# Feed-forward chunks multiplied inside the cross-attention stage, and a last chunk of 192 columns

### What is the reference?

```python
x = x + self_attention(layernorm(x))
x = x + cross_attention(layernorm(x), ctx)
# feed-forward, INTER = 2752
def fake_quant(t, axis):
    s = jnp.maximum(jnp.max(jnp.abs(t), axis=axis, keepdims=True) / QMAX, 1e-08)
    return jnp.clip(jnp.round(t / s), -QMAX - 1.0, QMAX) * s
def qlinear(x, w):
    return jnp.einsum('bsh,oh->bso', fake_quant(x, -1), fake_quant(w, 1))
h = silu(qlinear(n, w_gate)) * qlinear(n, w_up)     # n = layernorm(x)
x = x + qlinear(h, w_down)
```

### Which lines change?

In the cross stage TensorE multiplies the first tile's first two chunks (gate and up) after the last tile's projection and ahead of its turn. Their accumulators, input and scales are reserved for both stages and loaded in the cross stage; the order in which the cross stage's buffers lie is changed for it, and the probability buffers' rows get 376 instead of 375 places. In the feed-forward stage the second tile's first two chunks come ahead of the first tile's turn. The last chunk has 192 columns, two rows of 96, and the rounded row's padding is set once. The cross stage's last stores are awaited in the feed-forward stage, and its square root stands ahead of the last copies.

```diff
@@ cross stage, sync engine
-                if s == HEADS + 19:
+                if s == HEADS + 4:
+                    sp.wait_ge(turnp_done, HEADS - 2 * QUADS)
+                    ffn.load_late(sp, 2, 3)
+                if s == HEADS + TURN_LAG:
+                    sp.wait_ge(turnp_done, HEADS)
+                    ffn.load_late(sp, 3, 4)
+                if s == HEADS + MIX_AT:
                     sp.wait_ge(mixed_done, HEADS // QUARTER)
-                    ffn.load_late(sp, 2, CHUNKS)
-            for i in range(2):
-                sp.wait_ge(sum_stored[i], 16 * (TILES // 2))
-            sp.wait_ge(xq_stored, 16 * TILES)
+                    sp.wait_ge(projected, 2 * (TILES - 2))
+                    sp.wait_ge(xq_stored, 16)
+                    ffn.load_first(sp, xqT)
+                    ffn.load_late(sp, 4, CHUNKS)
@@ cross stage, scalar engine
+                    if s == begin[-1] + 48 and half == 0:
+                        act.wait_ge(stats_done, TILES)
+                        act.activation(root[:, 0, :], stats[:, :, 1], ACT.Sqrt, bias=eps[:, 0:1]).then_inc(rooted, 1)
...
-            act.wait_ge(stats_done, TILES)
-            act.activation(root[:, 0, :], stats[:, :, 1], ACT.Sqrt, bias=eps[:, 0:1]).then_inc(rooted, 1)
@@ cross stage, tensor engine
+            def inner_ahead():
+                pe.wait_ge(ffn.xq_in[At(0, 0)], 16)
+                pe.wait_ge(bias_done, HEADS)
+                for c in range(AHEAD):
+                    pe.wait_ge(ffn.inner_in[c], 16)
+                    ffn.multiply(pe, ffn.xq, At(0, c), c)
...
+                if s == begin[-1] + 2 * HALF_AT:
+                    inner_ahead()
                 t = tile_at(s, TURN_X)
@@ sizes
+AHEAD = 2
+CHUNK_WIDTHS = [min(HALF, INTER - c * HALF) for c in range(CHUNKS)]
@@ FeedForwardWeights
+    def load_first(self, sp, xqT):
+        sp.dma_start(self.xq[:, :, :].rearrange("p k n -> p (k n)"), xqT[0, :, :]).then_inc(self.xq_in[At(0, 0)], 16)
+        for c in range(AHEAD):
+            for dst, row in zip(self.scales, (0, ROWS)):
+                self.load_scale(sp, dst, c * HALF, row, c, self.scale_in[c])
+
+    def multiply(self, pe, rows, u, c):
+        weights, row = (self.early[c], 0) if c < EARLY else (self.late, (c - EARLY) * CHUNK_ROWS)
+        for w, acc in enumerate((self.gate_acc[u.i], self.up_acc[u.i])):
+            for k in range(KC):
+                ins = pe.matmul(acc[:, 0:CHUNK_WIDTHS[c]], rows[:, k, :], weights[:, row:row + CHUNK_SIZES[c], w, k, 0:CHUNK_WIDTHS[c] // CHUNK_SIZES[c]],
+                                start=k == 0, stop=k == KC - 1)
+        ins.then_inc(self.multiplied[u], 1)
@@ feed-forward stage, sync engine
-            load_xq(At(0, 0))
-            for c in range(CHUNKS):
+            for c in range(AHEAD, CHUNKS):
...
             load_x(At(0, 0))
             load_x(At(0, 1))
+            for i in range(2):
+                sp.wait_ge(weights.sum_stored[i], 16 * (TILES // 2))
+            sp.wait_ge(weights.xq_stored, 16 * TILES)
@@ feed-forward stage, tensor engine
             def body(at, first, last):
-                inner(at, first)
-                if not first:
+                inner(at, range(AHEAD if at.t < 2 else 0, CHUNKS))
+                if first:
+                    inner(at + 1, range(AHEAD))
+                else:
                     down(at - 1)
                 turn(at)
@@ cross stage, buffers
-        prob = [mem(f"x_prob{i}", [S, QUADS, S2], F32) for i in range(RING)]
+        prob = ahead.prob
```

More of the change, by code:

```diff
@@ L496, in load_first @@
         self.load_att(sp, At(0, 1))
+RING = 4
 class CrossAhead:
@@ L514, in __init__ @@
             self.k_in = [mem(f"x_k{i}", [3 * DH, QUADS, S2P], F32R) for i in range(2)]
+            prob = [mem(f"x_prob{i}", [S, QUADS, S2P], F32) for i in range(RING)]
+            self.prob = [ring[:, :, 0:S2] for ring in prob]
             self.v_in = [mem(f"x_v{i}", [SC, CH, KV], F32) for i in range(2)]
-        self.size = ffn.size + 4 * P + 2 * P + S2P + 4 * 2 * (QUADS * HPG * S + QUADS * S2P + CH * KV)
+        self.size = ffn.size + 4 * P + 2 * P + S2P + 4 * 2 * (QUADS * HPG * S + QUADS * S2P + CH * KV) + 4 * RING * QUADS * S2P
         self.fixed_in = sem("x_fixed_in")
@@ L1457, in fused_cross_block @@
     HEADS = B * H
-    RING = 4
     LEAD = 2
@@ L1509, in fused_cross_block @@
         q_in, k_in, v_in = ahead.q_in, ahead.k_in, ahead.v_in
-        prob = [mem(f"x_prob{i}", [S, QUADS, S2], F32) for i in range(RING)]
+        prob = ahead.prob
         probT = [mem(f"x_probT{i}", [SC, CH, QUADS, 2, S], F32) for i in range(2)]
         hide = mem("x_hide", [S, S2], F32)
+        att_high, att_rest = [None] * ATT, [None] * ATT
+        for i in reversed(range(ATT)):
+            att_high[i] = mem(f"x_att{i}_high", [P, KC, P], F32R)
+            att_rest[i] = mem(f"x_att{i}_rest", [P, KC, P], F32R)
         eps = mem("x_eps", [P, 1], F32)
@@ L1523, in fused_cross_block @@
         split.job(woT, wo[0], wo_raw, wo_rest, pieces=2)
-        att_high = [mem(f"x_att{i}_high", [P, KC, P], F32R) for i in range(ATT)]
-        att_rest = [mem(f"x_att{i}_rest", [P, KC, P], F32R) for i in range(ATT)]
         xsum = [mem(f"x_sum{i}", [P, D], F32) for i in range(2)]
@@ L1540, in fused_cross_block @@
         score = [psum(f"x_score{i}", [P, HALF]) for i in range(SCORES)]
+        mixed = psum("x_mixed", [P, QUADS, P])
         with ExitStack() as given_up:
@@ L1544, in fused_cross_block @@
         turned_x = [psum(f"x_turned_x{i}", [P, KC, P], BF16) for i in range(TURNED)]
-        mixed = psum("x_mixed", [P, QUADS, P])
         acc = psum("x_acc", [P, HALF])
@@ L1560, in fused_cross_block @@
         whole_done, x_turned, x_taken = sem("x_whole_done"), sem("x_turned"), sem("x_taken")
-        sum_stored = [sem(f"x_sum_stored{i}") for i in range(2)]
-        xq_stored = sem("x_xq_stored")
+        sum_stored, xq_stored = ffn.sum_stored, ffn.xq_stored
         rooted, root_inverse, scale_ready = sem("x_rooted"), sem("x_root_inverse"), sem("x_scale_ready")
@@ L1909 @@
 EARLY = 1
+AHEAD = 2
 CHUNK_SIZES = [min(CHUNK_ROWS, ROWS - c * CHUNK_ROWS) for c in range(CHUNKS)]
+CHUNK_WIDTHS = [min(HALF, INTER - c * HALF) for c in range(CHUNKS)]
 def chunk_of(c):
-    return slice(c * HALF, c * HALF + CHUNK_SIZES[c] * P)
+    return slice(c * HALF, c * HALF + CHUNK_WIDTHS[c])
 class FeedForwardWeights:
@@ L1926, in __init__ @@
         self.inner_in = [sem(f"f_inner_in{c}") for c in range(CHUNKS)]
+        self.scale_in = [sem(f"f_scale_in{c}") for c in range(AHEAD)]
+        self.xq_in = Signal(sem, "f_xq_in", dma=True)
+        self.sum_stored = [sem(f"x_sum_stored{i}") for i in range(2)]
+        self.xq_stored = sem("x_xq_stored")
+        self.multiplied = Signal(sem, "f_multiplied")
         self.size = 4 * TILES + EARLY * CHUNK_ROWS * 2 * KC * P * 2
+        with ExitStack() as given_up:
+            _, psum = memory(nc, given_up)
+            self.gate_acc = [psum(f"f_gate_acc{i}", [P, HALF]) for i in range(2)]
+            self.up_acc = [psum(f"f_up_acc{i}", [P, HALF]) for i in range(2)]
     def allocate(self, mem):
@@ L1936, in allocate_early @@
             self.late = given_up.enter_context(self.nc.sbuf_tensor("f_gate_up_late", [P, late, 2, KC, P], BF16))
-        self.overlaid = self.size + 4 * P + 2 * P + S2P + late * 2 * KC * P * 2
+            self.scales = [given_up.enter_context(self.nc.sbuf_tensor(f"f_{name}_scale_first", [P, AHEAD * HALF], F32)) for name in ("gate", "up")]
+            self.xq = given_up.enter_context(self.nc.sbuf_tensor("f_xq0", [P, KC, P], BF16))
+        self.overlaid = self.size + 4 * P + 2 * P + S2P + late * 2 * KC * P * 2 + 2 * 4 * AHEAD * HALF + 2 * KC * P
     def load_chunk(self, sp, dst, start, c):
@@ L1942, in load_chunk, with load_scale, scales_count @@
                      self.gate_up[rows, :, :].rearrange("r p n -> p r n")).then_inc(self.inner_in[c], 16)
+    def load_scale(self, sp, dst, place, row, c, signal):
+        first = row + c * CHUNK_ROWS
+        if CHUNK_WIDTHS[c] == HALF:
+            src = self.scale_rows[first:first + CHUNK_ROWS, :].rearrange("r n -> (r n)").rearrange("(o n) -> o n", o=1)
+            sp.dma_start(dst[:, place:place + HALF], src.to_broadcast([P, HALF])).then_inc(signal, 16)
+            return
+        width = CHUNK_WIDTHS[c] // CHUNK_SIZES[c]
+        for n in range(CHUNK_SIZES[c]):
+            src = self.scale_rows[first + n:first + n + 1, 0:width]
+            sp.dma_start(dst[:, place + n * width:place + (n + 1) * width], src.to_broadcast([P, width])).then_inc(signal, 16)
+    def scales_count(self, c):
+        return 16 * 2 * (1 if CHUNK_WIDTHS[c] == HALF else CHUNK_SIZES[c])
+    def load_first(self, sp, xqT):
[10 more added lines that the diff above has]
+        ins.then_inc(self.multiplied[u], 1)
     def load_early(self, sp):
@@ L1958, in ffn_block @@
         mem("f_overlaid", [P, weights.overlaid], U8)
```

(65 more changed lines are left out.)

### What does the profiler show before the change?

The page is one execution under the profiler, slowest core; times in us unless marked ns, Lnnn a source line. Parts: engine busy times, 40 slices in busy tenths (PEclk is TensorE's granted clock), DMA queues, the critical chain, the costliest instruction groups (busy, mean ns, idle before and its releaser), DMA issues. The chain is left out here.

```text
span 2398.6 us, 42998 instructions
## 1 busy us (share of the span) xinstructions
PE 2296.1 (96%) x15597; PEld 1757.3 (73%) x15597; DVE 1484.0 (62%) x3724; ACT 1175.4 (49%) x3108; POOL 877.5 (37%) x890
## 2 busy tenths in 40 slices
PE   7999999989999999989999889999999969999998
PEld 6888888878888888868888667888788834444444
DVE  6987874335655666453232288898888745555554
ACT  4444444426555555641111189888988722222221
POOL 3666763214333333300000067655656512222221
PEclk9999999999999999989999979999999989999999
DMA  6766665673444444454343564545545380111110
GB/s 250 242 237 255 243 233 205 232 243 130 152 152 149 146 148 149 143 181 127 93 132 88 124 180 108 129 116 148 148 115 129 103 334 27 45 45 45 45 44 36
DMA packets 196563, 350.70 MB, mean 146 GB/s; under 512 B 85565, under 2 KB 133489, under 8 KB 193169
## 3 DMA queue, kind: packets, MB, share of 16 engines
q1 hardware_dynamic: 191824, 330.09, 43.5%
q10 hardware_dynamic: 4529, 17.85, 2.0%
HBM read 235.04 MB, written 112.86 MB: 145 GB/s over the span
## 5 line engine op out<-in xcount | busy, mean ns | idle before, releaser
L1636 ACT ACTIVATE x_prob<-x_prob,x_least 112x375 f32<-112x375 f32 x512 | 309.3, 607 | 45.8 <-DVE x_least L1717 44.5
L1697 POOL TENSOR_TENSOR x_prob<-x_prob,x_inverse 112x375 f32<-112x375 f32 x128 | 110.2, 861 | 558.8 <-DVE x_inverse L1722 558.8
L1717 DVE CUSTOM_DVE_ANT_0 x_prob<-x_score,x_hide 112x375 f32<-112x375 f32 x512 | 272.6, 543 | 42.7 <-issue 39.2
L1843 PEld LDWEIGHTS x_turned_p<-x_ident,x_prob 112*125 112x125 f32 x1536 | 245.5, 192 | 53.0 <-issue 9.1
L138 PE MATMUL a_acc<-a_w_high,a_x_high 128*128 128x512 f32 x672 | 267.2, 398 | 6.4 <-DVE a_w_rest L214 6.4
L959 ACT ACTIVATE s_prob<-s_biased,s_least 112x112 f32<-112x112 f32 x512 | 193.2, 379 | 155.1 <-DVE s_least L1066 152.5
L1843 PE MATMUL x_turned_p<-x_ident,x_prob 112*125 112x112 f32 x1536 | 253.9, 275 | 13.5 <-ACT x_probT L1630 7.3
L140 PE MATMUL a_acc<-a_w_high,a_x_rest 128*128 128x512 f32 x672 | 262.7, 391 | 0.0
L139 PE MATMUL a_acc<-a_w_rest,a_x_high 128*128 128x512 f32 x672 | 262.2, 390 | 0.0
L1024 POOL TENSOR_TENSOR s_scaled<-s_prob,s_inverse 112x448 f32<-112x448 f32 x128 | 136.4, 1065 | 307.1 <-PE s_turned_p L1149 254.6
L2126 POOL TENSOR_TENSOR f_h<-f_gated,f_upped 128x512 f32<-128x512 f32 x84 | 98.8, 1177 | 363.4 <-ACT f_gated L2108 362.0
(11 more groups left out here) (176 smaller groups left out, 5679.0 us busy)
## 6 DMA issues: line engine op xcount, KB each, us to landing
s_ctx<-in_ctxT SPq DMA_DIRECT2D x16, 1504.0 KB, 6.7
i_raw<-in_w_inner SPq DMA_DIRECT2D x22, 1024.0 KB, 8.0
x_q<-cross_q SPq DMA_DIRECT2D x96, 224.0 KB, 5.1
x_k<-cross_kT SPq DMA_DIRECT2D x96, 188.0 KB, 3.4
a_xin<-x_T SPq DMA_DIRECT2D x28, 512.0 KB, 4.2
cross_kT<-s_k2T SPq DMA_DIRECT2D x16, 752.0 KB
ffn_gate_up<-i_result ACTq DMA_DIRECT2D x22, 512.0 KB, 5.4
i_raw<-in_w_down SPq DMA_DIRECT2D x8, 1408.0 KB, 7.9
```

Source lines behind the costliest of these rows:

```text
L1636: act.activation(tile, tile, ACT.Exp, bias=least[u % RING][:, j:j + 1], scale=-1.0, accum_out=total[u % RING][:, j:j + 1]).then_inc(exp_do ...
L1717: dve.tensor_tensor_reduce(out=prob[u % RING][:, j, :], in0=score[h % SCORES][0:S, 0:S2], in1=hide[:, :], scale=-SCALE, scalar=-NEG, op0=A ...
L1843: ins = pe.transpose(turned_p[bank][0:SC, c, 0:S], prob[u % RING][:, j, c * SC:(c + 1) * SC], ident[0:S, 0:S])
```

### How fast was the old version?

| | |
|---|---|
| median of three runs | 2399.39 us |
| profiled execution, its own time | 2400.39 us |
| its span in the profile | 2398.6 us |
| TensorE busy (PE) | 2296.1 us, 96% |
| VectorE, ScalarE, GpSimd busy | 62%, 49%, 37% |
| mean granted TensorE clock | 0.981 of full speed |
| first matmul of the feed-forward stage | 1951.19 us |

### Faster or slower?

Change in run time: -0.89%.

The changed kernel takes 2376.31 us, the median of four runs (2375.42 to 2378.48); the kernel before, timed beside it, 2398.65 us (2397.38 to 2399.81). The ratio is 0.9911, with a 95% interval of 0.9896 to 0.9926, so the kernel became 22.3 us faster, by 0.9%. The profiled execution took 2375.44 us, with a span of 2373.7 us and a mean granted clock of 0.985 (before: 2398.6 us and 0.981).

A forecast was written before the change was run, and what follows sets the result against it. TensorE was taken to set the end where the change acts, so removed columns count in full. 18.7 us gained up to the first down product plus 5.2 us from the narrow chunk gave 23.9 us: 2375.5 us, range 2371 to 2383.

The forecast's parts named there:

- The idle time ahead of the last tile's turn: Cross stage's end: two chunks, 6.9 us, fill the 6.63 us hole; turn delayed about 0.3 us, given back by warm TensorE.
- The idle time ahead of the first tile's turn in the feed-forward stage: The second tile's two chunks, 6.9 us, cover the 6.46 us hole; the turn follows near 1969.3 and takes 2.1 us.
- a slow start: First tile's third chunk, after some 4 us idle: charged 3.60 and 2.31 us instead of 3.46.
- The first down product: After the four chunks left, ending near 1983.0 against 2001.68 before: 18.7 us gained.
- The narrow chunk: Last chunk, 192 of 256 columns: 0.87 us a group becomes 0.65, 0.43 us a tile, 5.2 us for twelve tiles.
- The store's wait: End of the cross stage: without this wait the next stage starts at about 1946.6 instead of 1948.5.
- The risk of the other side: Cross stage: probability rows of 1,504 bytes cost each of 512 heads 55 ns, 28 us, about 2403 us; slower: 0.03.
- the down weights: Feed-forward stage, smaller miss: landing after 1983 would cost 2 to 5 us, as would a longer cold stretch of TensorE.

### Why was the prediction right, and where it was not?

The prediction was 2375.5 us (2371 to 2383), 23.9 us less than before; measured are 2376.31 us, 22.3 us less by the runs taken side by side. The main cause of the gain is the one it named: TensorE sets the pace on both sides of the border between the cross and the feed-forward stage, and independent work was put into two of the three stretches in which it stood idle there (6.63, 7.21 and 6.46 us). From the end of the last projection to the first down product the traces have 65.4 us before and 47.0 after, 18.4 us of the gain. With one of the two fillings taken out, this stretch is 5.1 or 7.5 us longer; 0.9 us are columns of the first two tiles. The remaining 5 us or so lie mostly in the third idle time, between the last turn of the cross stage and the next matmul: the input is there already and the stage starts earlier. With the first tile's chunks back behind the turn and both of these kept, the next matmul starts 3.99 us after the turn begins, in the kernel before 8.25. Of these 4.3 us, 1.8 are the earlier start of the stage, and the load that no longer stands in the way took 2.62 us from issue to landing; no run took it back alone. Behind the first down product the narrower last chunk brings 5.1 us more.

- The idle time ahead of the last tile's turn (6.63 us) takes the first tile's two chunks, 6.9 us of work at full clock. It was predicted that the turn isn't held up by more than 0.3 us and gets a fast TensorE: the rounded row was ready at 1939.82, the turn began at 1940.00, and it took 0.61 us instead of 1.04. With these chunks left in the feed-forward stage the kernel took 2381.10 us, 4.8 us more.
- The idle time ahead of the first tile's turn in the feed-forward stage (6.46 us) takes the second tile's two chunks. With them behind the turn again the kernel took 2383.61 us, 7.3 us more, and its trace has 6.52 us of idle time back. That is more than the idle time itself, since the turn and the next group then run at a lower clock (0.50 and 0.56 granted, 1.00 in the changed kernel).
- The first tile's third chunk was charged a slow start, 3.60 and 2.31 us for its two groups, because TensorE still idles between the last turn and the first read of an accumulator. The chain of waits has 3.57 and 2.06 us, after an idle time of 4.72 us. The stretch around it has a granted clock of 0.50, the level of 1.2 GHz.
- The first down product was expected 46.7 us after the last projection ended, and came 47.0 us after it.
- The narrow chunk was sized at 0.43 us a tile. The groups of 192 columns start 0.66 us apart, those of 256 took 0.87, and the period went from 30.58 to 30.15 us. With the chunk wide again the period is 30.58 us; with the narrow chunk as the only part kept, the kernel was 5.7 us faster than before (ratio 0.9975, 0.9966 to 0.9984). The Trainium skill, page "TensorE: Matmul & The Clock Gate", section "Wait — 56ns, not 53.3ns?", puts the distance of matmuls at full clock at the columns over 2.4 GHz plus about 2.5 ns. By that page 192 columns would take 82.5 ns and eight such matmuls 0.66 us, an estimate; this trace agrees, with 0.66 us.

One step missed its reason, though not its size: "The stage ends without the store's wait, and I put the next stage at about 1946.6 instead of 1948.5", an earlier start by 1.9 us. The store's wait is half of the reason. Before, two chains ended together: the last store, awaited on the sync engine, and the square root with its table load on ScalarE (1.28 and 0.31 us) followed by two short operations on VectorE. From the last store's issue to the next stage's first load there are 3.39 us before and 1.61 after; with the stores alone put back there are 3.39, with the root alone put back 3.24, and with both 3.40. So a change that moved only the store's wait, as the prediction's sentence reads, would have gained about 0.15 us there (3.24 against 3.39). The size came out right because the change moved the square root too, which the prediction doesn't name as a reason; as far as its reasoning goes, that is luck.

The Trainium skill, page "ScalarE: Activation LUTs", section "What ACT_TABLE_LOAD costs", has about 1283 ns for the load and with a drain about 2.66 us for a switch. The load's row has 1.28 us here, but the whole is shorter: in the kernel with the square root put back behind the last copies the load starts at 1940.84 and the root at 1942.14, 1.30 us later. The measurement decides; with 2.66 us, an estimate by that page, the root's chain would have been the only one that holds the stage.

Two sizes in the spans stand in no term of the prediction, and partly cancel. The changed kernel's profiled execution reached the end of the last projection 3.1 us earlier, though the change touches no instruction of the stages before the cross stage, at whose first scores it already led by 3.4 us (1376.4 against 1379.8). And its last down product took 11.36 us instead of 9.67. Both go with the granted clock. From 1030 to 1040, 1050 to 1060 and 1060 to 1070 us it was 0.79, 0.91 and 0.92 before, and 0.94, 1.00 and 1.00 after; with TensorE's busy time of 10.00, 7.63 and 10.00 us that is 3.0 us of work, an estimate. The six kernels of the experiments, whose stages before the cross stage are the changed kernel's, reach the first scores between 1376.4 and 1378.7 us, so single executions with the same earlier stages differ by 2.3 us there, and most of this lead needs no cause in the change. The slow last product lies over a stretch with 0.66 and 0.50, after TensorE had idled 1.15 us. Of the eight profiled executions, the slow last product is in five (the changed kernel, and those without the chunks in the cross stage, with the second tile's chunks late, the stores early or the root late) and absent in three (the kernel before, the one with the wide chunk, the one with only the narrow chunk). Why that is so was not tried and stays open. It is worth 1.7 us in a trace, and may be part of why putting the wide chunk back cost 3.7 us in the times and not 5.9.

The risk of the other side, longer rows of the probability buffers slowing the 512 heads, did not occur: ScalarE's exponentials took 605 ns against 607, VectorE's score pass 543 in both. Nor did the down weights arrive too late: no wait for them stands ahead of the first down product.

### What carries over to other kernels?

At the border of two stages, read the idle times of the engine that sets the pace, and look on the far side for work whose inputs exist already: here two chunks of the next stage and two of the next tile filled two holes of 6.5 us, at the price of an accumulator layout and a few loads shared by both stages. Loading the next stage's first input in the present one shortens the wait at its start as well. Before moving a wait at the end of a stage, look for a second chain that ends at the same moment, as moving one alone gains next to nothing (0.15 us here for the store's wait). A hole costs more than its length where the clock falls in it (7.3 us for one of 6.5), and padding that an engine at its limit streams through is worth its columns on every tile.

### What did the runs show of the hardware?

The granted clock falls in an idle time of 4.7 us, but matmuls behind it are not slow for equally long in each execution. The first group behind it took 3.57 us in the changed kernel and with the wide chunk back, and 3.03 with the second tile's chunks late; the second group took 2.27, 3.10 and 2.48. Near the end, after the same 1.15 us of idle time, the last down product ran at full clock in three executions and for a part at half clock in five:

```profile
2355.00:2357.00 2.00, 2.00 (x8) 0.66 0.64 262
2357.00:2359.00 2.00, 2.00 (x6) 0.50 0.00 0
2359.00:2361.00 2.00, 2.00 (x10) 0.99 0.00 0
```

These are stretches of the changed kernel, with columns as above. TensorE was busy throughout these stretches, and the clock was lower in the first and half in the second nonetheless. Differences of 1 to 3 us between two single traces of such a kernel thus say nothing by themselves; the distance between two events inside one stage does.
